# Value product of a windowed attention moved from the head of the step to directly behind the scores, with two buffers for the transposed P

### What is the reference?

```python
x = x0 + time_mixing(layernorm(x0))           # (2, 4096, 256) fp32
y = layernorm(x)
for l in range(2):                            # DIM 256, 8 heads of 64, window 128, hidden 682
    q, k, v = split(shift_token(y) @ wqkv[l], 3)
    q, k = rotary_xpos(l2norm(q) * qs[l], l2norm(k) * ks[l])
    # each window of 128 queries sees its own 128 keys and those of the window before
    sim = where(mask, -inf, 8.0 * q @ k.T)    # per head and window: 128 x 256
    o = softmax(sim) @ v                      # the value product
    y = y + o @ wo[l]
    h = layernorm(shift_token(y)) * lg[l] + lb[l]
    a, g = split(h @ w1[l] + b1[l], 2)
    y = y + (a * gelu(g)) @ w2[l] + b2[l]
out = x + y
```

### What was edited?

TensorE's pv of unit t-6 moves from behind turn_r, at the head of the step, to behind the scores of unit t-4. `PT` gets two buffers, by the parity of the unit, and p_out waits for the pv of two units earlier. VectorE's o_norm moves from ahead of the output projection's sum to behind masked_max of unit t-4. The order in which PSUM banks are handed out follows TensorE's. ScalarE's list is not reordered: oT_hi stays between the MLP's last gelu and the squares of the next projection.

```diff
@@ def psum_order2(t):
     if live(6):
         yield "rT", t - 6
-        yield "pv", t - 6
...
         yield "scores", t - 4, 1, 1
+    if live(6):
+        yield "pv", t - 6
     if live(2):
         yield "qkv", t - 2, 1
...
-        PT = sb("PT", [8, 256])
+        PT = sb("PT", [2, 8, 256])
...
@@ pv(n, q), on TensorE
-                                            PT[:, 2 * c + par, s * 128:(s + 1) * 128],
+                                            PT[:, n % 2, 2 * c + par, s * 128:(s + 1) * 128],
...
@@ TensorE's steps
                 if live(6):
                     turn_r(t - 6)
-                    pv(t - 6, 0)
-                    pv(t - 6, 1)
...
                     scores(t - 4, 0)
                     scores(t - 4, 1)
+                if live(6):
+                    pv(t - 6, 0)
+                    pv(t - 6, 1)
...
@@ p_out(n, j), on ScalarE
-                w.wait_ge(S["p6"], 2 * (n - 1) + j // 2 + 1)
-                act.activation(PT[:, 2 * j:2 * j + 2, c0:c1_],
+                w.wait_ge(S["p6"], 2 * (n - 2) + j // 2 + 1)
+                act.activation(PT[:, n % 2, 2 * j:2 * j + 2, c0:c1_],
...
@@ VectorE's steps
-                if live(6):
-                    o_norm(t - 6)
                 if live(7):
                     x2_out(t - 7)
...
                     masked_max(t - 4, 0)
                     masked_max(t - 4, 1)
+                if live(6):
+                    o_norm(t - 6)
                 if live(11) and odd:
                     u_tail((t - 11) // 2)
```

### Where does the old version spend its time?

How to read it: one execution, slowest core, us unless ns; L and a number is a source line. 1 busy time by engine, 2 the same in 40 slices (tenths; PEclk the granted TensorE clock), 3 DMA queues, 4 the chain that set the end, 5 groups by cost and what they waited for, 6 DMA issues and landing times.

```text
span 2959.0 us, 67980 instructions
## 1 busy us (share of the span) xinstructions
PE 2839.2 (96%) x23460; PEld 2582.5 (87%) x23460; DVE 2208.8 (75%) x6587; ACT 2366.8 (80%) x5429; POOL 1643.3 (56%) x1652
## 2 busy tenths in 40 slices
PE   7999938999999999999999999999999999999987
PEld 6878826799999989999999999999999999999987
DVE  3979967778777777787777777777777777777763
ACT  4989946788888888888888888888888888888873
POOL 2323225666666666666666555666666666666643
PEclk9999968999999999999999999999999999999999
DMA  3152111111111111111110212111111111111000
GB/s 97 62 180 76 39 57 38 34 41 40 34 41 36 38 36 40 41 40 38 36 41 27 68 41 88 33 34 33 33 34 33 34 34 34 33 34 32 29 19 30
DMA packets 139624, 132.16 MB, mean 45 GB/s; under 512 B 16402, under 2 KB 134932, under 8 KB 138260
## 3 DMA queue, kind: packets, MB, share of 16 engines
q1 hardware_dynamic: 139284, 127.82, 14.2%
HBM read 77.33 MB, written 42.05 MB: 40 GB/s over the span
## 4 chain that ended last, share of the span: by engine, by line
PE 90%; DVE 3%; ACT 2%; POOL 2%; issue 2%; SPq 1%; DMA 1%; POOLq 0%; DVEq 0%; ACTq 0%
PE ps L385 50%; PE ps L359 10%; PE ps L469 8%; PE ps L455 7%; PE ps L443 7%; PE ps L428 4%; PE ps L479 2%; PE ps L405 1%; PE ps L497 1%; ACT Sm L730 1%; POOL rs L1200 1%; PE ps L346 1%; PE ps L534 1%; PE ps L533 0%; SPq L1383 0%
## 5 line engine op out<-in xcount | busy, mean ns | idle before, releaser
L730 ACT ACTIVATE Sm<-Sm,nb,sc 128x256 f32<-128x256 f32 (+1 forms) x1024 | 597.6, 588 | 2.2 <-DVE nb L1061 1.4
L1054 DVE CUSTOM_DVE_ANT_0 Sm<-ps,mask 128x256 f32<-128x256 f32 (+1 forms) x1024 | 368.3, 415 | 79.5 <-PE ps L443 77.3
L1127 DVE SCALAR_TENSOR_TENSOR Gl<-ps,vecs,Gl 128x256 f32<-128x256 f32 (+1 forms) x384 | 173.3, 479 | 317.5 <-ACT Gl L774 161.0
L385 PE MATMUL ps<-zTh,W1h 128*128 128x256 f32 (+1 forms) x1408 | 405.3, 288 | 0.0
L385 PE MATMUL ps<-zTl,W1h 128*128 128x256 f32 (+1 forms) x1408 | 397.4, 282 | 0.0
L385 PE MATMUL ps<-zTh,W1l 128*128 128x256 f32 (+1 forms) x1408 | 393.1, 279 | 0.0
L1200 POOL TENSOR_TENSOR rs<-rs,mhalf 128x16 f32<-128x16 f32 x128 | 372.3, 2909 | 0.0
L710 ACT ACTIVATE sq<-ps 128x512 f32<-128x512 f32 x256 | 152.5, 596 | 254.6 <-PE ps L385 254.1
L1291 POOL TENSOR_TENSOR uTl<-Gl,uTh 128x512 fp32r<-128x512 f32 (+1 forms) x192 | 211.0, 1105 | 254.6 <-ACT uTh L784 202.0
L385 PE MATMUL ps<-WQh,hTh 128*128 128x512 f32 x768 | 341.9, 445 | 2.8 <-DVE hTl L1011 2.8
L385 PE MATMUL ps<-WQl,hTh 128*128 128x512 f32 x768 | 305.0, 397 | 0.0
(11 more groups left out here) (188 smaller groups left out, 8982.4 us busy)
## 6 DMA issues: line engine op xcount, KB each, us to landing
tb<-tab SPq DMA_DIRECT2D x128, 128.0 KB, 2.3
xc<-x SPq DMA_DIRECT2D x32, 256.0 KB, 3.1
rwkv_scratch<-rw SPq DMA_DIRECT2D x32, 256.0 KB, 2.6
rk<-rwkv_scratch SPq DMA_DIRECT2D x64, 128.0 KB, 2.3
xin<-x SPq DMA_DIRECT2D x64, 128.0 KB, 2.2
x_scratch<-x SPq DMA_DIRECT2D x64, 128.0 KB, 1.7
y_scratch<-os SPq DMA_DIRECT2D x64, 128.0 KB, 4.1
y<-y_scratch SPq DMA_DIRECT2D x64, 128.0 KB, 4.0
```

The lines of the kernel that those rows point to most:

```text
L385: ins = pe.matmul(dst, L(a), R(b), start=start and i == 0, stop=stop and i == 2)
L730: act.activation(Sm[:, h, c0:c1_], Sm[:, h, c0:c1_], ACT.Exp, bias=nb[:, h:h + 1], scale=sc[:, n % 4, h:h + 1], accum_out=sm[:, n % 2, h:h ...
L1054: dve.tensor_tensor_reduce(Sm[:, h, c0:c1_], PS[:, bank["scores", n, q, h % 2], (h // 2 % 2) * 256 + c0:(h // 2 % 2) * 256 + c1_], mask[:, ...
L1127: dve.scalar_tensor_tensor(out=Gl[0:v, j % 4, :], in0=s, scalar=V("b1a", 6 * l + j, 0, v), in1=gl, op0=ALU.add, op1=ALU.mult).then_inc(S[" ...
```

### How long did it take before?

| | |
|---|---|
| time, median of 3 runs | 2962.12 us (2961.7 to 2962.24) |
| profiled execution | 2961.06 us, span 2959.0 us, granted TensorE clock 0.984 |
| TensorE matmul busy | 2839.2 us (96%) |
| TensorE weight load busy | 2582.5 us (87%) |
| ScalarE busy | 2366.8 us (80%) |
| VectorE busy | 2208.8 us (75%) |
| GpSimd busy | 1643.3 us (56%) |
| DMA | mean 45 GB/s |
| chain that ended last | TensorE 90%, VectorE 3%, ScalarE 2%, GpSimd 2%, issue 2% |

### Faster or slower?

Slower: a run takes 6.7% more time than it did.

The changed kernel takes 3161.56 us (median of 4 runs, 3159.26 to 3163.85), the kernel before 2961.98 us beside it: a ratio of 1.0674 (95% interval 1.0655 to 1.0692), 200 us slower. The profiled execution took 3161.8 us, its span is 3159.7 us, and TensorE's granted clock was 0.973 instead of 0.984.

What follows compares the result with a forecast made beforehand. The prediction took TensorE to bound the two layers, busy nearly throughout. A pair of steps was to become about 1.6 us longer, 64 pairs about 100 us, giving 3062 us, with a range of 2990 to 3110.

Steps and rivals of the forecast that it cites:

- first mechanism: On ScalarE, oT_hi keeps its place and must wait for o_norm, now behind masked_max, holding up all ScalarE does next.
- The step with the up and gate products: Second layer: key projection's square 1.8 us late, GpSimd's copy rob near 2031.75, so TensorE waits about 1.4 us at turn_r.
- The saved tiling switch: On TensorE, pv directly behind the tiled scores saves one 0.17 us idle per unit, about 23 us over 128 units.
- The step with the down products: Saved switch gives 0.2 us back; ScalarE, about 1 us late, delays P's transposes and the scores by perhaps 0.5 us.
- The term that was priced: In steps with down products, ScalarE about 1 us late delays the transposes of P and the scores by perhaps 0.5 us.
- One pair of the second layer taken for all 64: Both layers: a pair of steps becomes about 1.6 us longer, and 64 pairs give about 100 us.

### Why was the prediction wrong in size, and right in direction?

The prediction was 3062 us (2990 to 3110), 100 us slower; the change made the kernel 200 us slower, 3161.56 us. Direction and first mechanism held; the sum was half of what came. About a third of what was missed lies in the second layer (2.72 us lost per pair of steps instead of 1.6) and two thirds in the first (3.68 instead of 1.6).

**The main cause, shown.** VectorE's o_norm (pv's result times the reciprocals) now runs behind masked_max, and ScalarE's oT_hi (its rounding), whose place in ScalarE's list stayed, waits for it with everything behind it. That wait added alone to the kernel before, with TensorE's order untouched, gives 3162.97 us, in total the same as the whole change. (By layer it is not the same: 4.88 and 2.01 us per pair of steps, with the change 3.68 and 2.72; so the close match is partly chance, and the new order has a part too, below.) In the changed kernel ScalarE stands there 480.4 us in 128 waits, where it stood 0 before, and the chain that ended last went from 90% TensorE to 27% ScalarE, 24% VectorE and 23% TensorE: the two engines wait for each other in turn.

**The step with the up and gate products: right in its mechanism, too large in size.** Predicted was that o_norm ends late, that the square of the key projection starts about 1.8 us late, and that turn_r (TensorE's first work in a step, the transposes of the reciprocals) then waits 1.4 us for GpSimd's copy of them. In the trace of the changed kernel the square starts 1.65 us behind the end of the key projection (2124.47 against 2122.82, where the transposes behind it begin; before it was 0.20 us), and turn_r idles 0.97 us. Two terms were off and partly cancelled: masked_max ends 1.1 us earlier in its step than before (16.87 us behind turn_r instead of 18.00), not 0.5, and oT_hi holds the square up for 0.65 us, not 0.5. The step became 0.93 us longer with the change, and 1.81 us with the wait alone.

**The saved tiling switch: right, and too small.** Between turn_r and the next product lie 0.36 us (2106.30 to 2106.66) where 0.53 us lay before pv (2009.58 to 2010.11), so 0.17 us per step, and pv behind the scores pays nothing new (0.21 us from the start of the last scores to pv, and 0.21 before to the projection). The Trainium skill ("TensorEngine Tiling (Array Packing)", Key Properties) says that changing the tiling mode drains TensorE; by that rule one switch fewer saves time, and the trace agrees with its 0.17 us. Over 128 steps it is 22 us, and it does not show in the time.

**The step with the down products: the first step that failed.** It was put at 0.5 us lost, because ScalarE is late, less 0.2 regained; it became 1.78 us longer (17.01 to 18.79). The term that was priced is small: with the wait alone such a step became 0.17 us longer. The term that was put at nothing is the absence of pv at the head of the step. There it was cover: TensorE did these 1.9 us while ScalarE worked towards the exponentials (P) that TensorE needs next. Without it TensorE arrives early and stops, at a bank that VectorE's rotation of q still holds and at P. From start to start, 0.95 us lie ahead of the down product instead of 0.13, the second half of P's transposes takes 1.61 us instead of 0.96, and the scores 1.84 instead of 1.63; that is 1.68 of the 1.78 us. pv then follows the scores, where the projections wait for it. With the new order only in these steps, and ScalarE's oT_hi moved out of the way, such a step still takes 18.57 us; in the second layer, where moving oT_hi costs nothing, that is 39.33 us per pair against 37.74. So the new order costs by itself, but the two costs don't add up: the order without the wait costs 111 us (3121.43 us against 3009.82 with nothing but oT_hi moved), the wait without the order 200 us, both together 200 us.

**One pair of the second layer taken for all 64: the second step that failed.** The measured loss is 42.87 - 39.19 = 3.68 us per pair in the first layer and 40.46 - 37.74 = 2.72 in the second; 32 x 3.68 + 32 x 2.72 = 205 us, about the 200 measured. The sum used 1.6 for both, from rows of the second layer alone. In the first layer ScalarE also makes the pre-norm (the normed time mixing for a later unit) behind the held square, and TensorE stands for its low part: 53.4 us in 23 stops between 700 and 1700 us, 2.3 us in each pair of steps, where the kernel before had one such stop in its whole run (9.7 us).

**What cost little.** Behind 13 of these 23 stops TensorE's granted clock fell to 0.50 for some 3 us (behind 15 of 26 in all of the first layer). With each stop filled with idle transposes the clock stayed at 1.00 between 700 and 1700 us, and the kernel took 3155.71 us instead of 3161.56: 6 us. The slow stretches had seemed to be worth 39 us, 26 of about 1.5 us each (an estimate from the wider spacing of the products); with the 15 that there are it is 22 us, still far above 6. The trace of the changed kernel shows the same without the filling: from one stop's end to the next it takes 42.87 us without a slow stretch (951.40 to 994.27), and 43.07 (994.27 to 1037.34) and 43.25 us (1037.34 to 1080.59) with one. That TensorE's lost time was mostly slack is one more sign that the chain of ScalarE and VectorE sets the pace.

**What stays open.** No run took away only the stop at the bank in the steps with the down products. Its rows speak against a price of its own: with the new order in these steps alone, ScalarE shows no idle time from 2130.35 us to the end of the last exponential at 2138.60, and the last transposes of P start at 2138.65, so an earlier bank would have brought them no earlier. TensorE's order, the order of the banks, o_norm's place on VectorE and the second buffer were never tried apart. What the step with the down products loses lies ahead of and in its scores, while o_norm at its new place runs behind them, and with the new order in these steps alone the step that follows was no longer than before (20.81 us); so o_norm's place is not what costs there. This is read from rows, not from a run.

### What carries over to other kernels?

When an operation moves later in one engine's list, look in every other list for the instruction that waits for it: an engine that works in order stops there with all that follows, so the consumer has to move too, and that move has a price of its own where the list holds more. Before you call a block movable, ask what it hides where it stands: in a hand-made pipeline a matmul that nobody waits for is cover for another engine, and moved behind the next product it stands on the path. Price each kind of step and each layer from its own rows; here one pair of 64 stood for all, and the first layer lost over twice what that pair had given (3.68 us per pair against 1.6).

### What did the runs show of the hardware that was not expected?

TensorE's granted clock fell after a stop of 2.36 us in the first layer, when TensorE waited for the low part of the pre-norm. The stretches of the changed kernel around it (columns: stretch, length, busy us and count of each engine, granted clock, DMA share, GB/s), and its timeline of TensorE:

```profile
1036.00:1037.00 1.00, 0.00 (x0) 0.00 (x0) 0.99 (x3) 1.00 (x3) 0.51 (x1) 1.00 0.00 0
...
1038.00:1039.00 1.00, 1.00 (x8) 0.78 (x7) 1.00 (x3) 0.98 (x2) 0.89 (x1) 0.86 0.00 0
1039.00:1040.00 1.00, 1.00 (x6) 1.00 (x7) 1.00 (x3) 0.99 (x2) 0.39 (x1) 0.50 0.00 0
...
1041.00:1042.00 1.00, 1.00 (x7) 1.00 (x6) 0.90 (x3) 1.00 (x4) 1.00 (x2) 0.50 0.00 0
1042.00:1044.00 2.00, 2.00 (x18) 2.00 (x18) 1.20 (x4) 1.94 (x8) 0.69 (x2) 0.97 0.00 0
```

```profile
1039.34 0.42 PE L386 MATMUL ps<-WOl,oTh 128*128 128x256 f32 x1
1039.55 0.41 PE L386 MATMUL ps<-WOh,oTh 128*128 128x256 f32 x1
...
1043.07 0.28 PE L386 MATMUL ps<-W2h,uTh 128*128 128x256 f32 x1
1043.18 0.28 PE L386 MATMUL ps<-W2h,uTl 128*128 128x256 f32 x1
```

TensorE stood still, began again at 1037.34 us at full clock, and between 1038 and 1039 us (mean 0.86) the granted clock went to 0.50 (1.2 GHz of 2.4): products of the same shape come every 0.21 us instead of every 0.11 to 0.12 us, for some 3 us. It did not happen behind each such stop: between 700 and 1700 us there were 23, nearly all of 2.2 to 2.5 us, and the clock fell behind 13 of them and stayed at 1.00 behind the other 10. With 22 transposes of the identity in each stop it fell behind none. In the second layer, where the stop at turn_r was 0.97 us, the clock was 1.00 from 2000 to 2900 us. The Trainium skill ("TensorE: Matmul & The Clock Gate", HAM oscillation) tells of a kernel whose TensorE is slowed in every round because it waits for data in every round; the trace here agrees that a repeated wait slows TensorE again and again, but in 13 rounds of 23, not in every one, and the price was 6 us, as TensorE had slack.
